# A fused four-block kernel on one core: in its local attention the scores go ahead of the gates' products, a PSUM copy is halved, and a buffer gets a third slot

**Profile.** How to read it: one execution, slowest core, us unless ns; L and a number is a source line. 1 busy time by engine, 2 the same in 40 slices (tenths; PEclk the granted TensorE clock), 3 DMA queues, 4 the chain that set the end, 5 groups by cost and what they waited for, 6 DMA issues and landing times. The chain is left out here.

```text
span 3984.0 us, 102916 instructions
## 1 busy us (share of the span) xinstructions
PE 3442.9 (86%) x40985; PEld 2125.3 (53%) x40985; DVE 2975.4 (75%) x5754; ACT 2435.9 (61%) x4558; POOL 1397.3 (35%) x641
## 2 busy tenths in 40 slices
PE   5668768888859958999999999999999986999898
PEld 3356623333338826666666666666666663222785
DVE  6957657777649868778778778778778755887585
ACT  3436437777728826676676676676676652455573
POOL 4820011111100007666666666666666640000000
PEclk8879859999969979999999999999999997899899
DMA  1000057777511002322322322322322211100000
GB/s 41 0 12 1 14 189 226 232 230 229 179 35 46 11 2 68 100 56 62 97 56 63 96 58 60 97 56 63 96 57 61 59 44 59 35 22 16 13 17 11
DMA packets 174807, 285.80 MB, mean 72 GB/s; under 512 B 36979, under 2 KB 76916, under 8 KB 172404
## 3 DMA queue, kind: packets, MB, share of 16 engines
q1 hardware_dynamic: 173748, 278.48, 23.9%
q10 hardware_dynamic: 576, 0.69, 0.1%
HBM read 104.05 MB, written 74.45 MB: 45 GB/s over the span
## 5 line engine op out<-in xcount | busy, mean ns | idle before, releaser
L2303 POOL TENSOR_TENSOR b2f_norm<-b2f_norm,b2f_minus_half 128x16 f32<-128x16 f32 x192 | 554.8, 2909 | 276.1 <-DVE b2f_norm L2644 276.1
L2293 POOL TENSOR_TENSOR b2f_q<-b2f_q,b2f_q_part 128x1024 f32<-128x1024 f32 x96 | 228.2, 2377 | 656.2 <-DVE b2f_q_part L2634 656.2
L1725 ACT ACTIVATE b1a_weights<-b1a_b_ps 128x512 f32<-128x512 f32 x512 | 278.0, 598 | 39.6 <-PE b1a_b_ps L1650 36.1
L2586 ACT ACTIVATE b2f_v_rows<-b2f_q_ps 128x1024 f32<-128x1024 f32 x96 | 98.4, 1025 | 265.6 <-PE b2f_q_ps L2365 137.5
L1840 DVE TENSOR_REDUCE b1a_tops<-b1a_a_ps 128x1 f32<-128x512 f32 (+3 forms) x512 | 244.8, 502 | 19.7 <-PE b1a_a_ps L1606 18.2
L1557 POOL TENSOR_SCALAR b1a_k_op<-b1a_k_op,b1a_extra 128x1024 bf16<-128x1024 bf16 x32 | 90.6, 2843 | 448.6 <-DMA b1a_k_op<-part_copies 410.3
L1725 ACT ACTIVATE b3a_weights<-b3a_b_ps 128x512 f32<-128x512 f32 (+3 forms) x384 | 161.7, 505 | 136.3 <-PE b3a_b_ps L1660 135.2
L2643 DVE TENSOR_REDUCE b2f_norm<-xn 128x16 f32<-128x1024 f32 x192 | 234.3, 1220 | 13.6 <-ACT xn L2527 5.8
L2536 ACT ACTIVATE b2f_prob<-b2f_odd_ps,b2f_bias,b2f_norm 128x64 f32<-128x64 f32 x768 | 233.2, 443 | 7.5 <-DVE b2f_bias L2660 6.3
L2536 ACT ACTIVATE b2f_prob<-b2f_even_ps,b2f_bias,b2f_norm 128x64 f32<-128x64 f32 x768 | 233.3, 449 | 2.3 <-DVE b2f_bias L2660 2.3
L1733 ACT ACTIVATE b1a_e_sb<-b1a_e_ps 128x512 f32<-128x512 f32 x256 | 153.2, 599 | 123.5 <-PE b1a_e_ps L1592 120.1
(11 more groups left out here) (519 smaller groups left out, 9246.7 us busy)
## 6 DMA issues: line engine op xcount, KB each, us to landing
b2f_values<-b2f_v_rows SPq DMA_DIRECT2D x1534, 64.0 KB
position_scratch<-b1a_e_sb SPq DMA_DIRECT2D x128, 512.0 KB, 3.9
b1a_band<-position_scratch SPq DMA_DIRECT2D x128, 384.0 KB
b2f_wqkv<-in_b2f_wqkv SPq DMA_DIRECT2D x6, 1536.0 KB, 8.2
b2f_turn<-in_c_rotary SPq DMA_DIRECT2D x6, 1024.0 KB, 8.4
b1f_raw<-in_b1f_both SPq DMA_DIRECT2D x9, 512.0 KB, 3.5
part_copies<-b1a_parts SPq DMA_DIRECT2D x12, 256.0 KB
b2f_wo<-in_b2f_wo SPq DMA_DIRECT2D x6, 512.0 KB, 9.7
```

What stands on the lines that cost most here:

```text
L1725: act.activation(weights[:, s % P_RING, c, lo:QW], b_room(s, c)[:, lo:QW], ACT.Exp).then_inc(S.exps_ready, 1)
L2293: pool.tensor_tensor(G.q[:, g % 2], G.q[:, g % 2], G.q_part[:], ALU.add) \
L2303: pool.tensor_tensor(part, part, G.minus_half[:, 0:HEADS], ALU.pow) \
```

**Old kernel.**

| | us |
|---|---|
| median of three executions | 3980.16 |
| lowest, highest | 3975.45, 3986.25 |
| the profiled execution, its own time | 3985.77 |
| span in its profile (first to last instruction) | 3984.0 |

**Task.**

```python
for i in range(DEPTH):                                   # 6 layers
    x = attn_layer(shift_tokens(x), Wqkv[i], q_scale[i], k_scale[i], Wo[i]) + x
    x = ffn_layer(shift_tokens(x), ln_g[i], ln_b[i], W1[i], b1[i], W2[i], b2[i]) + x
```

**Patch.** It makes four edits.

1. `v_rows` gets three buffers instead of two (`V_RING`); the v copy of tile s waits for the moves of tile s-2 instead of s-1.
2. In a gates step the scores are issued ahead of the feed-forward products (behind v, as before them).
3. ScalarE's o copy of 1024 columns becomes two copies of 512, each with its own increment of `o_copied`.
4. The q turn waits for the first half of the o copy before its first four transposes and for the second half before its last four; the output product waits for both halves.

```diff
-            v_rows=two("v_rows", 2, QW), values=two("values", WINS, QW),
+            v_rows=M.sb("b2f_v_rows", [P, V_RING, 2, QW]), values=two("values", WINS, QW),
...
-                                     G.v_rows[WIN * w:WIN * w + WIN, g % 2, h]) \
+                                     G.v_rows[WIN * w:WIN * w + WIN, g % V_RING, h]) \
...
-                                         G.v_rows[P - WIN:P, 1 - g % 2, h]) \
+                                         G.v_rows[P - WIN:P, (g - 1) % V_RING, h]) \
...
-            def turn_rows(rows, ps, done):
+            def turn_rows(rows, ps, done, free=None):
 
                 for p in range(PAIRS):
+                    if free is not None and p % 4 == 0:
+                        free(p // 4)
                     ins = pe.transpose(ps[:, p // 4, cols(p % 4, P)],
...
             def output(g):
-                pe.wait_ge(S.o_copied, g + 1)
+                pe.wait_ge(S.o_copied, 2 * g + 2)
...
-                    if s >= 3:
-                        pe.wait_ge(S.o_copied, s - 2)
-                    turn_rows(G.q[:, (s - 1) % 2], here, S.qt_turned)
+                    turn_rows(G.q[:, (s - 1) % 2], here, S.qt_turned,
+                              (lambda half: pe.wait_ge(S.o_copied, 2 * (s - 3) + half + 1))
+                              if s >= 3 else None)
...
                 if s < n_tiles:
                     project_v(s)
-                feed(s, range(6))
                 if gates and 0 <= s - 1 < n_tiles:
                     scores(s - 1, here)
+                feed(s, range(6))
...
-                    act.activation(G.o_cols[:], pairs(here), ACT.Copy).then_inc(S.o_copied, 1)
+                    for j in range(2):
+                        act.activation(G.o_cols[:, 4 * j:4 * j + 4],
+                                       here[:, j].rearrange("p (c n) -> p c n", n=P), ACT.Copy) \
+                            .then_inc(S.o_copied, 1)
...
-                    if s >= 1:
-                        act.wait_ge(moved[(s - 1) % 2], moved_until(s - 1))
-                    act.activation(G.v_rows[:, s % 2].rearrange("t h n -> t (h n)"), flat(Z.q),
+                    if s >= 2:
+                        act.wait_ge(moved[s % 2], moved_until(s - 2))
+                    act.activation(G.v_rows[:, s % V_RING].rearrange("t h n -> t (h n)"), flat(Z.q),
```

More of the change, by code:

```diff
@@ L2177 @@
 QK_SCALE = 8.0
+V_RING = 3
 def block2_ffn(nc, K, W, w, xn, x):
@@ L2275, in _ @@
                             sp.dma_start(G.values[HD2 * h:HD2 * h + WIN, g % 2, w],
-                                         G.v_rows[WIN * (w - 1):WIN * w, g % 2, h]) \
+                                         G.v_rows[WIN * (w - 1):WIN * w, g % V_RING, h]) \
                                 .then_inc(moved[g % 2], 16)
```

**Outcome.** Change in run time: -1.6%.

The changed kernel took 3922.97 us (median of four executions, 3918.06 to 3924.99) beside 3979.14 us for the kernel before: a ratio of 0.9843 with a 95% interval of 0.9817 to 0.9868, or 56 us faster (forecast: 3931 us). The profiled execution took 3922.12 us with a span of 3920.3 us, 63.7 us under the span before.

The account below looks back on a forecast made before the run. TensorE was taken to bound the kernel, losing time to an instruction stall and its half-clock echo. A cycle falls from 74.7 to 72.5 us, 49 us over 22 cycles: 3937 profiled, 3931 us median; 8-in-10 range 3905 to 3965.

Parts of the forecast that it names:

- What bounds the kernel: Whole cycle of four steps: TensorE busy 86% of the span, the loss lying in the gates and mean steps.
- the stall and its echo: Gates step: weighing stops 2.16 us for instructions; the next step's q projection then runs at half clock, costing 1.5 us.
- Scores ahead: Gates step: scores before the products bring k turn from 26.59 to 23.4 us, TensorE waiting 1.4 us for ScalarE's exponentials.
- The rest of the mean step: Mean step from k turn on: 14.35 us plus 0.06 for the halved copy.
- Leftovers: Loss expected to stay per cycle: 0.2 us of stalls elsewhere and 0.56 us for cycles loading weights.
- The third buffer: v copy's wait for the moves: gain between nothing and 0.38 us a cycle, 8 us; taken as nothing.
- The halves: Halved o copy in every step: square of q sets the output product, 0.06 us later a step, 6 us lost.
- The sum: Cycle after the change: 71.8 us plus leftovers makes 72.5 against 74.7, 2.2 us in each of 22 cycles, 49 us.
- The lower end of the range: The forecast's own range, fast end: 3912 us, if no leftovers remain (0.76 x 22 = 17 us less).
- this rival: Mean step: TensorE's wait before k turn halves the clock, 33 us back, 3964 us; chance 0.10.
- The stall neither stayed nor moved ahead: Gates step, two rivals: stall stays at the weighing, 3965 us (0.07), or moves ahead of the products, 4002 us (0.06).
- ScalarE's bound: K turn of the mean step waits for ScalarE's exponentials; rival without this bound: 31 us more gain, 3900 us, chance 0.05.

Follow-up runs that it names:

- weigh_first: Three v buffers, one output-column copy, gates-step order v, weighing, gates' products, scores, against the kernel before: 3949.6 us, ratio 0.9908.
- later_v_behind: Three v buffers, one copy, weights one step later, v behind the scores in gates steps too, against the kernel before: 3922.5 us, ratio 0.9865.

**Why the prediction was right, point by point.**

- **What bounds the kernel** was read rightly: the stall and its echo in two steps of four. The runs show the cause of the ordinary stall, two bursts back to back (made in spread steps, it costs 51 us; taken apart by another order, it goes). In the steps that load weights a stop of about 2 us stays even with the bursts apart, until the loading is moved. That the bursts drain an instruction store is still an inference, from the packet sizes and from the weights' traffic that lengthens the stall; no run reads the store itself.
- **Scores ahead.** K turn of the next step was put at 23.4 us; it is 2652.94 - 2629.78 = 23.2. ScalarE's chain binds as worked out, 1.11 us of waiting for the forecast 1.4, and the clock held.
- **The rest of the mean step** was put at 14.41 us and takes 19.56 - 5.68 = 13.88. This is the term that was most mis-sized. I carried over the 2.27 us from k turn to the output product, of a step in which the o copy waited for the o turn. Here the o turn is long done, the o copy starts in ScalarE's queue straight behind the exponentials (2652.60), and the output product follows k turn by 1.80 us. That is worth 0.5 us in 17 cycles, 8 us.
- **Leftovers** were 0.76 us a cycle. Measured: 71.80 - (23.16 + 13.88 + 34.00) = 0.76, the same number. 0.46 of it is in the five cycles that load weights (73.28 us on average, 71.34 in the others), for which 0.56 was put; 0.30 is spread over the others, for which 0.2 was put.
- **The third buffer** was taken at nothing with 8 us as the upper end. It is worth 19 us alone and 11 beside the order. The step that failed was that the new order hides the wait in gates steps. It hides it from the products, but ScalarE's late v copy also stands ahead of the GELU chain, which sets k turn (23.51 us with two buffers, 23.15 with three). The 8.0 us of the mean steps were read rightly as a bound, and only 2.6 of them went.
- **The halves** were put at 6 us lost, 0.24 us a cycle. Their mechanism was right (the square sets the output product). The size is 0.12 to 0.19 us a cycle where no step stops and 0.02 as the stage's length stands, so 0 to 4 us. The rows behind it are exponentials (L1725) and not copies; in the full change the two copies themselves hold ScalarE for 0.97 us (2634.39 to 2635.36 in the gates step shown), near the 0.98 of the forecast.
- **The sum**: 2.2 us a cycle forecast, 2.92 measured. 0.5 of the difference is the rest of the mean step and 0.2 the earlier k turn. Over 22 cycles that is 16 us, and the profiled execution, put at 3937, took 3922. The median is only 8 us below its forecast because the profiled execution before stood 5.6 us above its median and this one 0.9 below: that closeness is luck. The lower end of the range should have been 3914 by its own terms (3931 - 17), not 3912, which changes nothing here.
- **The rivals.** The clock did not halve behind the new wait of 1.11 us. The argument against this rival, that it held after 1.83 us, was weak: in `weigh_first` it halved behind 3 of 20 waits of 1.54 us. The stall neither stayed nor moved ahead: the scores stopped for 2.3 us in seven steps. ScalarE's bound holds.

**What to carry to other kernels.**

Where an engine stops in a run of hundreds of short instructions and the profile gives only "issue", count the instructions against the packets of the instruction queue, and put long instructions between the runs; then ask which chain on another engine is next, and which order keeps that one short too. Do not issue bulk transfers in the step that needs instructions fastest. And compare variants by the length of the changed stage as well as by total time, as parts with the same code differ from run to run by more than a small edit is worth.

**What was not expected of the hardware.**

- The length of an idle time alone did not tell whether the clock would halve. With scores first it halved behind stalls of 1.87 and 1.88 us, and did not behind 2.84 us. Behind waits of 1.54 us it halved in 3 of 20 steps (`weigh_first`), behind waits of 1.67 us in none of 16 (`later_v_behind`).
- The same burst of 128 products with its loads took from 1.41 to 1.7 us in one kernel, with the clock whole, and now and then it also stopped for 0.2 to 0.9 us. A delay of hundredths of a microsecond shows in the length of a stage only if the steps with such stops are set aside.
- Executions of the same code ahead of the stage differed by 13.5 us between two profiles.
